# A graph network's edge stage: source rows gathered eight chunks ahead instead of four, in a loop eight chunks long

## The diff under test

`AHEAD` goes from 4 to 8: eight pairs of row buffers (sixteen buffers of 128 rows) with a semaphore each instead of four, and in GpSimd's list the gathers of chunk n stand ahead of the scatters of chunk n - 8. As a buffer's number must be known inside the loop's body, the other engines' loop has eight chunks in its body (4 chunks ahead of the loop, 11 passes, 6 chunks behind it; before 4, 23 passes and 2). To make room for the four new semaphores, five others are merged with neighbours or dropped.

```diff
+def over8(eng, count, body, first):
+
+    by = 8
+    last = (count - first) % by or by
+    for c in range(first):
+        body(c, c % 2, c // 2, c % 8, c // 8)
+    with eng.Fori(0, (count - first - last) // by) as i:
+        for c in range(first, first + by):
+            body(i * by + c, c % 2, i * (by // 2) + c // 2, c % 8, i + c // 8)
+    for c in range(count - last, count):
+        body(c, c % 2, c // 2, c % 8, c // 8)
...
-                            ins.then_inc(dst_off, 1)
-                            act.wait_ge(dst_off, shared_under(c) + 1)
+                            ins.then_inc(lanes_off, 1)
+                            act.wait_ge(lanes_off, shared_under(c) + 1)
...
-                            act.wait_ge(lanes_off, n + 1)
+                            act.wait_ge(lanes_off, shared_under(NCH) + n + 1)
...
-                AHEAD = 4
+                AHEAD = 8
                 y_src = [buf(f"y_src{q}", [P, CW, D]) for q in range(AHEAD)]
...
                 def edges_over(eng, body):
-                    over4(eng, NCH, body, first=4)
+                    over8(eng, NCH, body, first=4)
...
-                        setup = Chain(dve, set_up, 11)
+                        setup = Chain(dve, set_up, 12)
...
-                        v.tensor_scalar(rank[:, :], rank[:, :], -1.1, 70.0, ALU.mult, ALU.add).then_inc(rank_ready, 1)
+                        setup.step(v.tensor_scalar(rank[:, :], rank[:, :], -1.1, 70.0, ALU.mult, ALU.add))
...
-                        pe.wait_ge(set_up, 11)
-                        pe.wait_ge(rows_cleared, 2)
+                        pe.wait_ge(set_up, 12)
+                        pe.wait_ge(weight_ready, 3)
...
-                        act.wait_ge(rank_ready, 1)
+                        act.wait_ge(set_up, 2)
                         nc.scalar.activation(weight[:, :], rank[:, :], ACT.Exp).then_inc(weight_ready, 1)
                         for h in range(2):
-                            nc.scalar.copy(bank[h][2 * D:3 * D, :], zeros[2 * D:3 * D, 0:CE]).then_inc(rows_cleared, 1)
+                            nc.scalar.copy(bank[h][2 * D:3 * D, :], zeros[2 * D:3 * D, 0:CE]).then_inc(weight_ready, 1)
```

More of the change, by code:

```diff
@@ L326, in front @@
                      "place_ready", "get_ready"))
-                (dst_hot_ready, dst_hot_too, dst_off, marked, table_ready, off_ready, src_hot_ready, src_hot_too, looked, chosen_ready, act_ready, ranked,
-                 vals_ready, pick_ready, packed_ready, rel_row_ready, rel_spread, list_ready, lanes_off) = (
+                (dst_hot_ready, dst_hot_too, marked, table_ready, off_ready, src_hot_ready, src_hot_too, looked, chosen_ready, act_ready, ranked,
+                 pick_ready, packed_ready, rel_row_ready, rel_spread, list_ready, lanes_off) = (
                      fsem(n) for n in (
-                         "dst_hot_ready", "dst_hot_too", "dst_off", "marked", "table_ready", "off_ready",
+                         "dst_hot_ready", "dst_hot_too", "marked", "table_ready", "off_ready",
                          "src_hot_ready", "src_hot_too", "looked",
-                         "chosen_ready", "act_ready", "ranked", "vals_ready", "pick_ready", "packed_ready",
+                         "chosen_ready", "act_ready", "ranked", "pick_ready", "packed_ready",
                          "rel_row_ready", "rel_spread", "list_ready", "lanes_off"))
@@ L1639, in edges_fast @@
                     "z0_ready", "sq0_ready", "var0_ready", "rs0_ready", "y0_ready", "source_chain"))
-                unpack_ready, s_hi_ready, s_rest_ready, s_mid_ready, s_lo_ready, rows_cleared = (sem(f"h_{n}") for n in (
-                    "unpack_ready", "s_hi_ready", "s_rest_ready", "s_mid_ready", "s_lo_ready", "rows_cleared"))
+                unpack_ready, s_hi_ready, s_rest_ready, s_mid_ready, s_lo_ready = (sem(f"h_{n}") for n in (
+                    "unpack_ready", "s_hi_ready", "s_rest_ready", "s_mid_ready", "s_lo_ready"))
                 (put_ready, same_ready, pick_ready, picked, placed, turned, turned_out, hid_mm, hid_ready,
                  flow_mm, y_lo_ready, summed, sums_ready, ech, hot_ready, hi_ready, rest_ready, mid_ready, lo_ready,
-                 windowed, added, set_up, rank_ready, weight_ready, y_hi_ready, y_rest_ready, y_mid_ready) = (
+                 windowed, added, set_up, weight_ready, y_hi_ready, y_rest_ready, y_mid_ready) = (
                      sem(f"h_{n}") for n in (
@@ L1648, in edges_fast @@
                          "hot_ready", "hi_ready", "rest_ready", "mid_ready", "lo_ready", "windowed", "added", "set_up",
-                         "rank_ready", "weight_ready", "y_hi_ready", "y_rest_ready", "y_mid_ready"))
+                         "weight_ready", "y_hi_ready", "y_rest_ready", "y_mid_ready"))
                 attr_main = edge_attr[0:(NCH - 1) * CE, :].rearrange("(c u p) d -> c p u d", p=P, u=U)
```

## What the kernel has to compute

```python
def _L1_gnn_ref(x, edge_index, edge_attr, W1f, b1f, W2f, b2f, W1b, b1b, W2b, b2b, W1n, b1n, W2n, b2n):
    def _mlp(h, W1, b1, W2, b2):
        return jax.nn.relu(jax.nn.relu(h @ W1 + b1) @ W2 + b2)
    past, future = (edge_index[0], edge_index[1])
    x_past = x[past]
    x_future = x[future]
    fwd_in = jnp.concatenate([x_future, x_past, edge_attr], axis=1)
    flow_fwd = _mlp(fwd_in, W1f, b1f, W2f, b2f)
    fwd_agg = jax.ops.segment_sum(flow_fwd, future, num_segments=x.shape[0])
    bwd_in = jnp.concatenate([x_past, x_future, edge_attr], axis=1)
    flow_bwd = _mlp(bwd_in, W1b, b1b, W2b, b2b)
    bwd_agg = jax.ops.segment_sum(flow_bwd, past, num_segments=x.shape[0])
    flow_total = jnp.concatenate([fwd_agg, bwd_agg], axis=1)
    return _mlp(flow_total, W1n, b1n, W2n, b2n)

edge_index = jnp.stack([src, dst])
x = _layernorm(x + _L0_gnn_ref(x, edge_index, 3), axis=-1)
x = _layernorm(x + _L1_gnn_ref(x, edge_index, edge_attr_16, ...), axis=-1)
return x
```

## The kernel as it stood

| | before |
|---|---|
| device time, median of 3 (lowest to highest) | 2525.89 us (2520.51 to 2528.72) |
| the profiled execution, its own time | 2521.53 us |
| span of its trace | 2519.3 us |
| GpSimd (POOL) busy | 1747.0 us, 69% |
| VectorE (DVE) busy | 2047.7 us, 81% |
| TensorE (PE) busy | 1740.0 us, 69% |
| ScalarE (ACT) busy | 1210.6 us, 48% |
| mean granted TensorE clock | 0.798 of full speed |

### Its profile

The page is one execution under the profiler, slowest core; times in us unless marked ns, Lnnn a source line. Parts: engine busy times, 40 slices in busy tenths (PEclk is TensorE's granted clock), DMA queues, the critical chain, the costliest instruction groups (busy, mean ns, idle before and its releaser), DMA issues. The chain is left out here.

```text
span 2519.3 us, 61817 instructions
## 1 busy us (share of the span) xinstructions
PE 1740.0 (69%) x18555; PEld 1198.7 (48%) x18555; DVE 2047.7 (81%) x6323; ACT 1210.6 (48%) x2923; POOL 1747.0 (69%) x1492
## 2 busy tenths in 40 slices
PE   0234457765666566664888888888898788748886
PEld 0223346653333333332565555555565555536664
DVE  3998988885666688887898888888888888838887
ACT  0877047773444455554444444444444444325664
POOL 5877777766777676552688888888888888853331
PEclk9999997776666655555888888888888987869998
DMA  2045124446999533333555555555555555447775
GB/s 51 14 105 144 30 63 144 136 143 156 211 208 213 132 94 90 93 94 109 94 98 96 94 94 96 95 94 95 95 94 94 94 94 94 70 109 194 191 197 128
DMA packets 550465, 286.06 MB, mean 114 GB/s; under 512 B 351728, under 2 KB 468312, under 8 KB 550336
## 3 DMA queue, kind: packets, MB, share of 16 engines
q1 hardware_dynamic: 351484, 236.05, 34.0%
q0 software_dynamic: 87808, 22.57, 12.9%
q10 hardware_dynamic: 111044, 26.04, 5.3%
HBM read 180.97 MB, written 103.48 MB: 113 GB/s over the span
## 5 line engine op out<-in xcount | busy, mean ns | idle before, releaser
L1711 POOL DMA_INDIRECT backward<-h_sums,h_put_src x392 | 636.9, 1625 | 139.3 <-issue 82.9
L888 PE MATMUL bank<-spread,lanes 128*128 128x128 f32 (+1 forms) x1568 | 530.0, 498 | 292.3 <-DVE spread L728 211.2
L888 PEld LDWEIGHTS bank<-spread,lanes 128*128 128x128 f32 x1568 | 356.0, 286 | 465.6 <-ACT lanes L1047 253.7
L429 POOL DMA_INDIRECT ring<-in_x_dram,src_get x328 | 342.9, 1045 | 122.5 <-issue 97.2
L746 DVE TENSOR_TENSOR node_sums<-node_sums,bank 128x128 f32 (+1 forms) x784 | 276.4, 352 | 107.9 <-PE bank L888 31.5
L1701 POOL DMA_INDIRECT h_y_src<-y_rows,get_c x196 | 209.1, 1067 | 101.8 <-issue 101.5
L446 POOL DMA_INDIRECT late<-means,get_c x196 | 193.5, 987 | 108.2 <-issue 50.1
L1047 ACT ACTIVATE lanes<-off,one 128x256 f32<-128x256 f32 (+1 forms) x294 | 159.7, 543 | 219.3 <-PE bank L888 214.1
L446 POOL DMA_INDIRECT ring<-means,get_c x196 | 199.8, 1019 | 81.5 <-issue 59.5
L1973 PE MATMUL bank<-h_unpack,h_s_part 128*32 128x512 bf16 x588 | 200.9, 495 | 0.0
L1980 PE MATMUL bank<-h_feat_t,w1e 128*128 128x512 f32 x196 | 125.2, 725 | 64.7 <-ACT h_feat_t L2051 64.2
(11 more groups left out here) (304 smaller groups left out, 5239.7 us busy)
## 6 DMA issues: line engine op xcount, KB each, us to landing
means<-node_sums SPq DMA_DIRECT2D x98, 256.0 KB
backward<-zeros SPq DMA_DIRECT2D x98, 256.0 KB
h_y_win<-y_lanes SPq DMA_DIRECT2D x392, 64.0 KB
h_rows<-src_padded SPq DMA_DIRECT2D x98, 256.0 KB
x_in<-means SPq DMA_DIRECT2D x49, 256.0 KB, 3.8
y_rows<-y_out SPq DMA_DIRECT2D x49, 256.0 KB, 2.3
y_lanes<-y_out SPq DMA_DIRECT2D x49, 256.0 KB, 2.7
h_at<-place_dram SPq DMA_DIRECT2D x98, 128.0 KB
```

The costliest lines, as they stand in the source:

```text
L429: pool.indirect_dma_start(ring[n % RING][:, u, :], None, x, bass.IndirectOffsetOnAxis(get[SRC][:, n, u:u + 1].bitcast(U32), 0)).then_inc(g ...
L888: ins = nc.tensor.matmul(bank[h][:, u * w:(u + 1) * w], lanes[h][:, u, :], spread[h][:, u * w:(u + 1) * w], start=True, stop=True)
L1711: pool.indirect_dma_start(backward[u // 2], bass.IndirectOffsetOnAxis(ix_put[m % 2][:, u:u + 1].bitcast(U32), 0), sums[m % 2][:, u, 0:D], ...
```

## On the chip

Run time went up by 0.94%.

The kernel got slower: 2548.68 us (median of 4 runs, 2546.37 to 2554.25) against 2526.85 us for the kernel before beside it, a ratio of 1.0094 (95% interval 1.0075 to 1.0112): 22 us by the medians, some 24 us by the ratio. The profiled execution took 2550.9 us, its span 2549.2 us, 29.9 us more than the span before.

The account below looks back on a forecast made before the run. The prediction took GpSimd to set the edge stage's pace at 10.5 us per chunk. Eight gathers moved into its initial idle time gave -11 us, the lost backlog at the end +2, together -9 us: 2517 us, range 2511 to 2525.

Parts of the forecast that it names:

- Eight gathers move into GpSimd's idle time ahead of its first scatter: Edge stage start: eight extra gathers need 10 us of GpSimd's 19.58 us idle before its first scatter, saving 11 us behind.
- GpSimd eats up its backlog at the end: Last nine chunks: scatters alone take GpSimd 7.7 us each, others need 9.65 us, so GpSimd waits; about 2 us lost.
- Half as many loop ends: Edge stage loop: half as many loop ends, VectorE's gap there 0.42 us, are hidden behind GpSimd.
- A stall in fetching: Doubled loop body: fetch stalls of TensorE or VectorE beyond their spare time give about 2605 or 2525 us; slower: 0.06.
- Stalls under 6.5 us per pass are hidden: Edge stage loop: TensorE and VectorE have 0.8 us spare per chunk, 6.5 us per pass; only longer fetch stalls slow it.
- the sum: Edge stage: GpSimd's 1.92 us per scatter and 1.38 us per gather make 10.5 us per chunk; moved gathers give -9 us.
- The 9.65 us per chunk of the other engines: Edge stage, before GpSimd's backlog reached the other engines: six chunks took 57.9 us, 9.65 us each, faster than GpSimd's 10.5.

## Looking back

### Why the prediction was wrong

The prediction was 2517 us, 9 us faster; the kernel was some 24 us slower (2548.7 us). The main cause is the loop body of eight chunks: VectorE and TensorE fetch its code again on every pass and stand still for 3 to 4 us at its head each time. With the loops of eight alone, gathers as before, the kernel took 2558.9 us, 32.9 us more than before, and in its trace the edge stage was 30.1 us longer.

- **Eight gathers move into GpSimd's idle time ahead of its first scatter: 11 us less behind it.** Right. With gathers eight chunks ahead in a loop of four the kernel took 2516.6 us, 9.4 us less than before, and GpSimd's idle time there fell from 19.6 to 9.2 us. In the changed kernel the same gain is there under the loss: 2558.9 - 2548.7 = 10.2 us.
- **GpSimd eats up its backlog at the end: 2 us lost.** Too large for the gathers alone, where its one wait in the tail above 0.3 us was 0.57 us; in the changed kernel, with no backlog left, its waits in the tail exceed their 0.3 us by 8 us in all.
- **Half as many loop ends, of 0.42 us each on VectorE, hidden behind GpSimd.** This is the step that failed: the price of a loop end. The 0.42 us of VectorE's gap was the price of jumping back in a body of four. In a body of eight VectorE stands at each of ten jumps for 3.6 to 4.1 us, and again for 1.2 to 1.9 us soon after, and TensorE for 2.8 to 3.5 us. In each of these stalls a packet of that engine's instruction queue is moving. The bytes on the instruction queues rose from 1.40 to 3.92 MB. The Trainium skill says in "Runtime: NRT & Kernel Launch", section "Instruction fetch mechanics", that an engine keeps 2048 instructions (TensorE) or 512 (the others) in blocks of 256 fetched in sequence, and that a taken branch to a target that is not there stalls for the fetch. For TensorE the trace agrees with those sizes: it issued 278 matmuls and weight loads per chunk, so 1,112 in a body of four, which was not fetched again, and 2,224 in one of eight, which was. For VectorE the sizes alone do not tell it: the trace has about 60 of its instructions per chunk, those on registers and semaphores included, so some 245 in a body of four and 470 in one of eight, still under 512, and yet with VectorE's loop of eight its queue moved 64 packets from 1300 to 2150 us, in ten passes, against 4 before. Where between four and eight chunks its limit lies was not tried. A stall in fetching was the way to a slower time that the prediction named, and got 6 chances in 100.
- **Stalls under 6.5 us per pass are hidden, as the other engines have 0.8 us to spare per chunk.** This is why the chance was so small, and it was wrong by itself. With the body of eight on VectorE alone, stalls of 5.8 us on the mean in a pass, the kernel took 2543.6 us, +17.7 us; on TensorE alone 2535.7 us, +9.7 us. In one trace of each the edge stage grew by 14.8 and 12.7 us, and with VectorE's loop the stage behind it took 8 us more, which was not explained. In both GpSimd had no more than 2 us of extra idle time behind its first scatter. What grew was the time of its own instructions, by 13 us: the sum had taken 1.92 us for a scatter and 1.38 us for a gather as fixed, and they depend on what VectorE runs beside them. In the kernel before, ScalarE waited in 79 of some 82 chunks for scatters to land, and VectorE in 78 for ScalarE, and so VectorE and GpSimd met at the same place in every chunk; with VectorE's loop of eight ScalarE waited for them only 15 times, and 34 scatters in place of 4 began under VectorE's comparison of ids, taking 2.01 us on the mean where the others took 1.63. That is some 10 of the 13 us. A delay of VectorE of 1.0 us in every fourth chunk, with no fetch at all, lengthened GpSimd's instructions by 7.2 us, mostly its gathers, and the kernel by 6.6 us.
- **The rest of the loss is GpSimd waiting.** With both engines stalling, the spare time is gone. From GpSimd's first scatter to its last the changed kernel is 26.8 us longer: -11.0 for the eight gathers, +12.3 for longer instructions (7.6 of them in the gathers, 1.11 us each instead of 1.07), +25.5 for waits, of which some 18 fall at the passes and 8 in the tail. Another 2.7 us came before its first scatter (1.9 of them before its first gather, in the front stage, not looked into), and 0.4 us after its last.
- **The 9.65 us per chunk of the other engines was optimistic.** In the changed kernel ScalarE no longer waits for scatters to land, so GpSimd hardly holds the others back, yet a pass takes 86.7 us; less the 5.2 us that VectorE stands at its head, that is 10.2 us per chunk. ScalarE now waits 53.7 us for loads of the windows (4.9 before). That this is what slows them is argued from the trace and was not tried by itself.

That it is the jumps and not the amount of code: with sixteen chunks in the body the same amount is fetched at 4 jumps instead of 10, and the kernel took 2533.0 us, where the change took 2548.7 and the gathers alone 2516.6. By these times that is 4.1 us per jump against 3.2. In the edge stage of the traces it is 15.1 us for four jumps and 37.0 us for ten, 3.8 and 3.7 us per jump: in proportion, as far as one execution of each can tell. The stage behind the edge stage, with the same code, took 302.8 us in the kernel with sixteen chunks and 292.6 us in the one with the gathers alone, which can hide that proportion in the whole time.

### What to carry to other kernels

A loop body that ran without fetching can start to fetch when it is made longer, on each engine by itself: before unrolling a loop further to name more buffers, count each engine's instructions in the body, and look afterwards whether the instruction queues move anything while the loop runs. The count alone would not have warned for VectorE here. If more buffers are wanted, compute the buffer's place at run time; here that kept the body at four chunks and turned some 24 us lost into 9 us gained. An engine's time per instruction, read from a stretch in which it runs in step with another one, holds only as long as they stay in step, so a stall "hidden" by a backlog may still be paid for: here 1.0 us of delay in every fourth chunk, with GpSimd never waiting for it, cost some 7 us.

### What the runs showed of the hardware

- A jump back to code that has to be fetched again stood VectorE for 3.6 to 4.9 us in 34 cases (three kernels with a body of eight have ten each, the one with sixteen has four), whichever length the body had, against 0.42 us where nothing was fetched. A second gap of 0.9 to 2.2 us followed it in each.
- Unrolled code shows no such stall: the kernel with sixteen chunks in its body has 18 chunks outside its loop and only its four jumps show one.
- A scatter that GpSimd begins in the first 0.6 us of VectorE's comparison of 128x1024 ids (1.22 us) is held until VectorE pauses: 2.56 us instead of 1.6 in the kernel before, at 1280.0 us, and up to 2.63 us with VectorE's loop of eight. In that kernel all 34 scatters that began at any point of the comparison ended 0.06 to 0.09 us after the start of VectorE's instruction behind the pause. The Trainium skill, "SBUF — State Buffer", section "SBUF: two separate sides", has VectorE's instructions with two inputs in SBUF and GpSimd's that read SBUF take turns on one pair of ports, for a whole instruction. The trace agrees, and shows more: VectorE ran the comparison (1.22 us) and three further instructions (0.69, 0.39 and 0.22 us) without a pause, and a scatter that began 0.10 us into the comparison took 2.54 us, until the pause of 0.20 us behind them; it got in at none of the three seams before.
- The stage behind the edge stage took 292.6 to 302.8 us in the traces of these kernels although its code is the same. Over 250 us of it the mean granted clock was 0.99 with the gathers alone (292.6 us) and 0.96 with VectorE's loop of eight (302.7 us), where its mean was 0.67 in one stretch of 4 us, behind 4 us in which TensorE was busy for 3.94. That the clock makes the difference was not shown. For the change it is no part of the loss: 294.5 us before, 294.9 us after.
